# A normalised, filtered convolution block: statistics, normalisation and engine order changed in the first phase

## What was changed

The mean and the variance of the next image come from the statistics instruction on VectorE, two of it in each step over 128 values for one column, in place of ScalarE's squares and the running sums of VectorE and GpSimd. The normalisation moves from GpSimd to VectorE, as one subtraction and one multiplication for two groups at a time, and so do the two halves of its split on ScalarE and VectorE. The leaky step (the scaled Relu on ScalarE, the maximum and minimum on VectorE) becomes one instruction over the three banks of z_ps. The copies of the last ten columns move from ScalarE to GpSimd. The lags and the order within a step are new on each engine, and the pipeline is four steps deeper. The loops take four steps a turn.

```diff
+SPAN = 32
+PART = SPAN * JG // 2
 
...
-        FIRST = 10
-        LAG = 6
+        FIRST = 12
+        LAG = 10
...
-            def add_x(q):
-
-                x_loaded(pool, q)
-                wait(pool, s_ax2, q)
-                pool.tensor_tensor(acc_x[:, JP:JG], acc_x[:, JP:JG], ring[:, slot_part(q, JP, JG), :],
-                                   ALU.add).then_inc(s_ax2, 1)
-
             def boundary(n):
-                pool.wait_ge(s_az, 2 * n + 4)
-                pool.wait_ge(s_stat, n + 1)
-                pool.sem_inc(s_pass, 1)
-                state["n"] = n
-
-            def lead(k, s, stats_too):
-                g, on = gated(k, 0)
-                if on:
-                    wait(pool, s_xl, g - 1)
-                    if not isinstance(g, int):
-                        pool.sem_inc(s_pass, 1)
-                    st = stats[:, bass.ds(state["n"] % 2, 1)]
-                    pool.tensor_tensor(xn[:, s], ring[:, slot(g), :],
-                                       st[:, :, 0:1, :].rearrange("p a b w -> p (a b) w").broadcast_to([P, JG, W]),
-                                       ALU.subtract).then_inc(s_xc, 1)
-                    pool.wait_ge(s_xc, g + 1)
-                    if not isinstance(g, int):
-                        pool.sem_inc(s_pass, 1)
-                    pool.tensor_tensor(xn[:, s], xn[:, s],
-                                       st[:, :, 1:2, :].rearrange("p a b w -> p (a b) w").broadcast_to([P, JG, W]),
-                                       ALU.mult).then_inc(s_xn, 1)
-                g, on = gated(k, 0)
-                if on and stats_too:
-                    add_x(g + G)
-                g, on = gated(k, 4)
+                pass
+
+            def lead(k, u, stats_too):
+                g, on = gated(k, 8)
+                s = u % 2
                 if on:
                     pool.wait_ge(s_zh, g + 1)
                     wait(pool, s_wmm, g - 1)
                     pool.tensor_tensor(ZD[1][:, s].rearrange("p a b -> p (a b)"), zk[:, s],
                                        ZD[0][:, s].rearrange("p a b -> p (a b)"), ALU.subtract).then_inc(s_zl, 1)
-                    for q in range(2):
-                        if q:
-                            pool.wait_ge(s_zl, g + 1)
-                        src = ZD[q][:, s, 8:9, MAIN:UP]
-                        pool.tensor_tensor(ZC[q][:, s], src.broadcast_to([P, CG, REM]),
-                                           corner_mask.rearrange("p (c r) -> p c r", r=REM),
-                                           ALU.mult).then_inc(s_zc, 1)
-
-            state = {}
-            pool.wait_ge(s_az, 2)
-            for q in range(CH):
-                add_x(q)
-            with pool.Fori(CH, G) as q:
-                add_x(q)
+                    pool.wait_ge(s_zl, g + 1)
+                    pool.tensor_tensor(ZC16[:, s], Z16[:, s, :, CG:CG + 1, MAIN:UP].broadcast_to([P, 2, CG, REM]),
+                                       corner_mask.rearrange("p (a c r) -> p a c r", a=1, r=REM)
+                                       .broadcast_to([P, 2, CG, REM]), ALU.mult).then_inc(s_zc, 1)
+                    pool.tensor_copy(ZT16[:, s], Z16[:, s, :, 0:CG, MAIN:UP]).then_inc(s_zc, 1)
+
             over_groups(pool, lead, boundary)
...
         @block.scalar
...
-            def square(q, s):
-                x_loaded(act, q)
-                wait(act, s_asq, q - 1)
-                act.activation(sq[:, s], ring[:, slot(q), :], ACT.Square).then_inc(s_sq, 1)
-
             def boundary(n):
                 act.wait_ge(s_var, n + 1)
                 act.activation(std[:], mom[:, 1, :], ACT.Sqrt).then_inc(s_std, 1)
 
-            def lead(k, s, stats_too):
-                o = 1 - s
-                g, on = gated(k, 4)
+            def lead(k, u, stats_too):
+                s, o = u % 2, 1 - u % 2
+                g, on = gated(k, 7)
                 if on:
-                    for c in range(3):
-                        act.wait_ge(s_zmm, 3 * g + c + 1)
-                        wait(act, s_zk, 3 * (g - 1) + c + 1)
-                        act.activation(zr[:, c], z_ps[:, c, 0:3 * UP], ACT.Relu, scale=0.2).then_inc(s_zr, 1)
+                    act.wait_ge(s_zmm, g + 1)
+                    wait(act, s_zk, g)
+                    act.activation(zr[:], z_ps[:, :, 0:3 * UP], ACT.Relu, scale=0.2).then_inc(s_zr, 1)
                 g, on = gated(k, 5)
                 if on:
-                    act.wait_ge(s_zl, g + 1)
-                    wait(act, s_wmm, g - 1)
-                    act.activation(ZT[1][:, o], ZD[1][:, o, 0:CG, MAIN:UP], ACT.Copy).then_inc(s_zt[1], 1)
-                g, on = gated(k, 3)
-                if on:
                     act.wait_ge(s_vmm, g + 1)
-                    wait(act, s_zmm, 3 * (g - 1))
+                    wait(act, s_zmm, g - 1)
                     act.activation(VD[0][:, o].rearrange("p i a -> p a i"), v_ps[:, :, 0:2 * VW],
                                    ACT.Copy).then_inc(s_vh, 1)
-                g, on = gated(k, 1)
-                if on:
-                    act.wait_ge(s_xn, g + 1)
-                    wait(act, s_vmm, g - 1)
-                    act.activation(XD[0][:, o], xn[:, o], ACT.Copy).then_inc(s_xh, 1)
-                g, on = gated(k, 0)
-                if on and stats_too:
-                    square(g + G, s)
-                g, on = gated(k, 4)
-                if on:
-                    act.wait_ge(s_clip, g + 1)
-                    wait(act, s_wmm, g - 1)
-                    wait(act, s_zc, 2 * (g - 1))
-                    act.activation(ZD[0][:, s].rearrange("p a b -> p (a b)"), zk[:, s], ACT.Copy).then_inc(s_zh, 1)
-                g, on = gated(k, 5)
+                if s == 0:
+                    g, on = gated(k, 2)
+                    if on:
+                        act.wait_ge(s_xn, g // 2 + 1)
+                        wait(act, s_vmm, g - 2)
+                        act.activation(XD[0][:, 1 - u // 2], xn[:, 1 - u // 2], ACT.Copy).then_inc(s_xh, 1)
+                g, on = gated(k, 9)
                 if on:
                     act.wait_ge(s_wmm, g + 1)
                     wait(act, s_omm, g - 1)
                     act.activation(WD[0][:, o], w_ps[:], ACT.Copy).then_inc(s_wh, 1)
                     act.activation(RD[0][:, o], r_ps[0:CG * REM, 0:H], ACT.Copy).then_inc(s_wh, 1)
-                g, on = gated(k, 4)
+                g, on = gated(k, 7)
                 if on:
-                    act.wait_ge(s_zh, g + 1)
-                    act.activation(ZT[0][:, s], ZD[0][:, s, 0:CG, MAIN:UP], ACT.Copy).then_inc(s_zt[0], 1)
-
-            for q in range(CH):
-                square(q, q % 2)
-            with act.Fori(CH // 2, G // 2) as i:
-                for s in range(2):
-                    square(i * 2 + s, s)
+                    act.wait_ge(s_clip, g + 1)
+                    wait(act, s_wmm, g - 1)
+                    wait(act, s_zc, 2 * (g - 1))
+                    act.activation(ZD[0][:, o].rearrange("p a b -> p (a b)"), zk[:, o], ACT.Copy).then_inc(s_zh, 1)
+
             over_groups(act, lead, boundary)
...
         @block.vector
...
-            def add_sq(q, s):
-                dve.wait_ge(s_sq, q + 1)
-                wait(dve, s_asq, q)
-                dve.tensor_tensor(acc_sq[:], acc_sq[:], sq[:, s], ALU.add).then_inc(s_asq, 1)
-                x_loaded(dve, q)
-                wait(dve, s_ax, q)
-                dve.tensor_tensor(acc_x[:, 0:JP], acc_x[:, 0:JP], ring[:, slot_part(q, 0, JP), :],
-                                  ALU.add).then_inc(s_ax, 1)
+            def part(n, k, u):
+
+                if u == 0:
+                    x_loaded(dve, n * G + k // SPAN * SPAN + (SPAN - 1))
+                for w in range(2):
+                    col = k % SPAN * 2 + w
+                    dve.bn_stats(parts[:, bass.ds(k // SPAN, 1), bass.ds(col, 1), :].rearrange("p a w f -> p (a w f)"),
+                                 ring[:, bass.ds((n % 2) * PAIRS + (k // SPAN) * (SPAN * JG), SPAN * JG), bass.ds(col, 1)]
+                                 .rearrange("p j w -> p (j w)")).then_inc(s_part, 1)
 
             def boundary(n):
 
-                dve.wait_ge(s_ax, n * G + G)
-                dve.wait_ge(s_ax2, n * G + G)
-                dve.wait_ge(s_asq, n * G + G)
-                dve.tensor_reduce(sums[:, 0, :], acc_x[:].rearrange("p j w -> p w j"), AX.X, ALU.add).then_inc(s_sum, 1)
-                dve.tensor_reduce(sums[:, 1, :], acc_sq[:].rearrange("p j w -> p w j"), AX.X, ALU.add).then_inc(s_sum, 1)
-                dve.wait_ge(s_sum, 2 * n + 2)
-                dve.memset(acc_x[:], 0.0).then_inc(s_az, 1)
-                dve.memset(acc_sq[:], 0.0).then_inc(s_az, 1)
+                dve.wait_ge(s_part, (n + 1) * (NCH * W))
+                dve.sem_inc(s_pass, 1)
+                fields = parts[:].rearrange("p a w (o f) -> p a w o f", f=3)
+                mean, spread = fields[:, :, :, :, 1:2], fields[:, :, :, :, 2:3]
```

(187 more changed lines are left out.)

## The program it belongs to

```python
def up_fir_down(x, f, up, down, pad, gain): ...   # separable 12-tap FIR, zero insertion, subsampling

def conv(x, bias, up_filter, down_filter):
    y = up_fir_down(x, up_filter, 2, 1, (11, 10, 11, 10), 4.0)      # 64x64 -> 138x138
    y = y + bias[None, :, None, None]
    y = where(y >= 0, y, 0.2 * y) * sqrt(2)
    y = clip(y, -256, 256)
    return up_fir_down(y, down_filter, 1, 2, (0, 0, 0, 0), 1.0)     # 138x138 -> 64x64

def ln_c(v):                                                        # over the 512 channels
    m, s = mean(v, axis=1), var(v, axis=1)
    return (v - m) / sqrt(s + 1e-6)

x = x + conv(ln_c(x), bias, up_filter, down_filter)
t = tokens(x)                                                       # (8, 4096, 512)
t = t + mixture_of_experts(layernorm(t), gate, w1, w3, w2)          # not touched
```

## Where the time went without the edit

| | before |
|---|---|
| time, median of 3 runs | 6929.27 us |
| the profiled execution's span | 7205.7 us |
| convolution phase | until about 3,300 us of the span |
| 1000 to 1500 us of the span: TensorE busy | 407.02 us |
| VectorE busy | 465.14 us |
| ScalarE busy | 387.95 us |
| GpSimd busy | 437.83 us |
| granted TensorE clock there | 0.96 |

### Profiler output for the unedited kernel

The page is one execution under the profiler, slowest core; times in us unless marked ns, Lnnn a source line. Parts: engine busy times, 40 slices in busy tenths (PEclk is TensorE's granted clock), DMA queues, the critical chain, the costliest instruction groups (busy, mean ns, idle before and its releaser), DMA issues. The chain is left out here.

```text
span 7205.7 us, 197350 instructions
## 1 busy us (share of the span) xinstructions
PE 5290.9 (73%) x62188; PEld 3696.1 (51%) x62189; DVE 4809.2 (67%) x10522; ACT 3731.1 (52%) x7395; POOL 5025.0 (70%) x4936
## 2 busy tenths in 40 slices
PE   3788888888888888886211122259999999999984
PEld 3666666666666666675211122235555555555544
DVE  8999999999999999886333444634544555445531
ACT  5777777777777777785111111224444444444431
POOL 5778988889989988885565665236666666666641
PEclk9999999999999999998555555579999999999996
DMA  5223223233323323222522212358888888788868
GB/s 122 79 78 85 84 84 85 85 87 90 85 83 85 85 83 85 65 72 88 55 55 62 67 55 74 110 127 176 174 170 172 172 177 177 170 172 172 176 128 315
DMA packets 872328, 822.32 MB, mean 114 GB/s; under 512 B 592019, under 2 KB 658451, under 8 KB 872213
## 3 DMA queue, kind: packets, MB, share of 16 engines
q1 hardware_dynamic: 726656, 505.49, 24.7%
q0 software_dynamic: 143936, 315.03, 21.8%
q10 hardware_dynamic: 1620, 0.64, 0.0%
HBM read 380.23 MB, written 440.75 MB: 114 GB/s over the span
## 5 line engine op out<-in xcount | busy, mean ns | idle before, releaser
L271 POOL TENSOR_TENSOR z_lo<-z_leaky,z_hi 128x1242 f16<-128x1242 f32 x512 | 1321.3, 2581 | 244.6 <-ACT z_hi L339 244.6
L1183 POOL DMA_INDIRECT tokens<-e_y,e_scatter_ids x512 | 797.9, 1558 | 631.2 <-ACT e_y L1229 514.1
L960 POOL DMA_INDIRECT slot_tokens<-r_tid_u,r_idx x676 | 709.8, 1050 | 631.2 <-issue 472.7
L314 ACT ACTIVATE z_relu<-z_ps 128x414 f32<-128x414 f32 x1536 | 788.3, 514 | 425.9 <-PE z_ps L471 410.0
L471 PE MATMUL z_ps<-c_up_cols_hi,v_hi 128*128 128x138 f16 (+1 forms) x5120 | 994.0, 237 | 0.0
L427 DVE SCALAR_TENSOR_TENSOR z_leaky<-z_ps,z_relu 128x414 f32<-128x414 f32 x1536 | 860.3, 580 | 197.3 <-ACT z_relu L314 181.8
L471 PE MATMUL z_ps<-c_up_cols_lo,v_hi 128*128 128x138 f16 (+1 forms) x5120 | 980.6, 232 | 0.0
L471 PE MATMUL z_ps<-c_up_cols_hi,v_lo 128*128 128x138 f16 (+1 forms) x5120 | 979.1, 232 | 0.0
L1296 PE MATMUL e_h_ps<-e_xt_hi,e_w_hi 128*128 128x512 f16 x2048 | 777.1, 379 | 1.0 <-DVE e_xt_lo L1249 1.0
L1296 PE MATMUL e_h_ps<-e_xt_lo,e_w_hi 128*128 128x512 f16 x2048 | 777.0, 379 | 0.0
L1296 PE MATMUL e_h_ps<-e_xt_hi,e_w_lo 128*128 128x512 f16 x2048 | 777.0, 379 | 0.0
(11 more groups left out here) (225 smaller groups left out, 17327.1 us busy)
## 6 DMA issues: line engine op xcount, KB each, us to landing
e_w_f<-w_dram SPq DMA_DIRECT2D x192, 512.0 KB
normed_rows<-zeros SPq DMA_DIRECT2D x132, 576.0 KB, 4.9
tokens<-zeros SPq DMA_DIRECT2D x132, 512.0 KB, 4.8
x_ring<-x_dram SPq DMA_DIRECT2D x128, 512.0 KB, 4.1
out_dram<-out_sb SPq DMA_DIRECT2D x512, 128.0 KB, 2.0
normed_rows<-r_rows SPq DMA_DIRECT2D x28, 1152.0 KB
r_xs<-out_dram SPq DMA_DIRECT2D x29, 1024.0 KB
tokens<-r_xt SPq DMA_DIRECT2D x28, 1024.0 KB
```

The lines of the kernel that those rows point to most:

```text
L271: pool.tensor_tensor(ZD[1][:, s].rearrange("p a b -> p (a b)"), zk[:, s], ZD[0][:, s].rearrange("p a b -> p (a b)"), ALU.subtract).then_in ...
L314: act.activation(zr[:, c], z_ps[:, c, 0:3 * UP], ACT.Relu, scale=0.2).then_inc(s_zr, 1)
L960: pool.indirect_dma_start(slots, bass.IndirectOffsetOnAxis(ap=idx[:, s, i, k:k + 1], axis=0), tid_u[:, s, i:i + 1], None, bounds_check=E * ...
L1183: pool.indirect_dma_start(xtok, bass.IndirectOffsetOnAxis(ap=scatter_ids[:, s, t:t + 1], axis=0), yb[:, s, t], None, compute_op=ALU.add).t ...
```

## On the chip

Change in run time: +21.7%.

The changed kernel takes 8429.99 us (median of 4 runs, 8426.82 to 8433.99) against 6928.35 us before: the ratio is 1.2166, with a 95% interval of 1.2148 to 1.2183, so 1,502 us slower. The profiled execution spans 8427.6 us. The last result of the convolution phase is written at 4844.9 us of the span, before at 3358.0: 1,487 us later, so the whole loss lies in the phase that was changed. (The later phases took 3,848 us in the profiled execution of before and 3,583 after, which is why the two spans differ by less than the timed runs.)

What follows compares the result with a forecast made beforehand. The prediction took a closed ring through TensorE, ScalarE and VectorE as the bound: 7.6 us a group against 6.35, about 1.25 us more for some 512 groups, 640 us, giving 7,560 us, range 7,390 to 7,820; slower: 0.92.

Steps and rivals of the forecast that it cites:

- the ring: Once per step, without overlap: cols_up, Relu, leaky step, clip, v_lo, rows_up, back to cols_up; 7.6 us a group with handovers.
- Its 2.26 for cols_up: TensorE's cols_up within the closed chain of waits: about 2.26 us, bias matmuls included.
- Its way to the other side: v_lo and rows_up delay nothing; cols_up, Relu, leaky step alone take 5.2 us, total 6,370 us; faster by over 0.2%: 0.06.
- the term for TensorE: TensorE's share of the closed chain of waits: cols_up about 2.26 us and rows_up 0.75 us.
- If TensorE's clock falls in its longer waits, it is worse than my sum: Caveat on TensorE's waits: a lower clock would make the kernel slower than the 7.6 us a group; no size given.
- VectorE's other work fits into the wait: VectorE's remaining work in each step was to fit into the 4 us in which it would otherwise wait.
- VectorE's load fall somewhat: On VectorE, trading the running sums for statistics and normalisation was to lower its load somewhat; no size given.
- A quicker first statistics pass and four more fill steps about cancel: At the start of the convolution, time saved in the first statistics and time added by a deeper pipeline were to offset.

## Afterwards

### Why the prediction was right in its mechanism and wrong in its size

The forecast was 7,560 us, 632 us slower than before; the kernel became 1,502 us slower.

**Main cause: the new order on TensorE closes a ring, and the wait in the ring lets TensorE's clock fall to half.** rows_up now stands in front of cols_up; it waits for v_lo, which VectorE makes behind the leaky step and clip of a group whose cols_up was TensorE's last work of the step before. With cols_up put back in front of rows_up, and nothing else changed, the time fell from 8,430 to 7,549 us. With the changed order kept and rows_down computed three times over, which fills the wait with matmuls, it fell to 7,718 us, with the clock at 0.99 in place of 0.82. So the 1,502 us divide into some 710 us for the half clock and some 800 for the rest, in the main the ring at the full clock. The order is not the only fault of the change: with it put back the kernel was still 635 us slower than before, on a second limit that the ring had hidden, VectorE's normalisation beside GpSimd's subtraction. With both out of the way it took 6,644 us, less than before.

**The ring was right.** The forecast added up 7.6 us from single durations: cols_up, Relu, leaky step, clip, v_lo, rows_up. The steps at the full clock measure 7.70 us. Its 2.26 for cols_up was a little short: in the trace of the kernel before cols_up took 2.38 us, from its first bias matmul at 1298.93 to rows_up at 1301.31. With TensorE kept busy, which makes nearly all steps such steps, the kernel took 7,718 us; the forecast, which assumed just that, was 7,560. Its way to the other side, a ring of cols_up, Relu and leaky step alone at 5.2 us a group and 6,370 us in all, left out VectorE's load: with the order put back that ring took 7,549 us, some 7.5 a group, and with GpSimd's subtraction made small as well 5.6 to 5.8 a group.

**The step that failed is the term for TensorE, taken at the full clock alone.** The forecast put cols_up and rows_up at 3.0 us and left the clock to a sentence behind the sum ("If TensorE's clock falls in its longer waits, it is worse than my sum"), with no time for it in the sum or the range. Measured, the two take 3.22 us from the start of rows_up to the Relu at the full clock and 5.93 at half. 27 of 42 steps lasted 9.2 to 10.4 us, and the mean within an image is 9.1. The rows of the kernel before could have given a bound for it: TensorE's 407 busy us of 500 are 5.2 us a group, so a turn of 7.6 us leaves it idle for 2.4 us or more in each step, and with twice the 3.0 us for those two passes a step is 10.6 us. The range had to reach some way there. The Trainium skill ("TensorE: Matmul & The Clock Gate", section "HAM oscillation — how this bites in real kernels") tells of a kernel that falls back to the slow clock in each wait for its data and starts every stretch of work slow. The windows here agree in part: 0.69 in one wait and 0.50 in the passes behind it, but after another wait as long the passes ran at 1.00.

**"VectorE's other work fits into the wait" was right for the time, though not for the reason given.** The forecast let VectorE's load fall somewhat and gave the normalisation no length of its own. In fact the multiplication took 2.9 us and x_lo 2.2 beside GpSimd's subtraction of 2.5 us; with that subtraction made small, the two took 0.8 us each. VectorE was busy for about 7.3 us of a step (399 of 500 us, 9.1 us a step), not less than the 5.9 of before but more. It fitted barely: in full-clock steps behind a multiplication the leaky step began some 0.3 us late (1335.15, the Relu over at 1334.81). The ring hid the rest: with GpSimd's operation made small, the kernel was not faster (8,527 us), and a step at the full clock still took 7.70 us. Only with the ring open did the same edit count, from 7,549 to 6,644 us. The Trainium skill ("SBUF — State Buffer", section "Who interferes with whom") says that a VectorE instruction with two SBUF inputs contends with a GpSimd instruction that reads SBUF. The runs agree: with GpSimd's subtraction made small the multiplication, whose inputs both lie in SBUF, fell from 2.91 to 0.80 us.

**"A quicker first statistics pass and four more fill steps about cancel" was wrong, and cost little.** The first pass was not quicker: the first normalisation starts at 100.6 us of the span, before at 89.2. With the fill steps the first result is written 36 us later than before.

### What to carry to other kernels

When an order of work is changed on in-order engines, write down for one step who waits for whom, and look for a ring that closes once a step; its length is a floor whatever the busy shares say, and here it came out within 2% from single durations (7.6 us against 7.70). Then ask what each engine does in the rest of that step: where TensorE waits for a third of it, as here, price its part of the ring at the half clock too. Work taken from an engine that is not the limit gains nothing, and moved to another engine it may grow where it runs beside a third one's instructions, as the multiplication did here from 0.80 us to 2.91: look for operations of equal size with unequal durations. And when one limit is lifted, expect the next: here each of the two alone kept the kernel slower than before.

### What the runs showed of the hardware that was not expected

More work made the kernel faster: 66 more matmuls a group, in a wait, took it from 8,430 to 7,718 us. The clock did not fall in every wait of the same length: one of 2.78 us ended in passes at 0.50, one of 2.87 us in passes at 1.00. And less work made it slower: with GpSimd's operation cut by eight ninths the time rose from 8,430 to 8,527 us, while the clock in 1000 to 1500 us went from 0.82 to 0.77. TensorE's waits for v_lo hardly changed (2.9 and 2.8 us a step), nor did the length of a step at either clock; more of the steps had their passes at the half clock (19 of 39 took 10.2 to 10.4 us, against 11 of 40). Why they did is open.
